# Patch products in plain fp32 with positions by a one-hot matmul, and the experts' two layers one tile apart

## The diff under test

Stage one. The patch products are done in plain fp32, one matmul for a chunk in place of three; the splits of patches and patch weights are gone. Position and bias, which were broadcast to 128 partitions and added by VectorE, become one more fp32r matmul into the same bank (a one-hot selector over the 16 positions, high and low part), and ScalarE copies the bank to `h_all`. Loads are put in another order, with the patch weights and the first half group ahead, the patches have more buffers, TensorE starts with 24 matmuls on a tile of ones, and the patches' products are spread between the setup and the ticks.

Stage two. Every engine's stream is cut in `first` (layer 1 and the split of the hidden values) and `second` (layer 2 and what follows it). TensorE does `first` of tile t+1, then `second` of tile t. Weights are split at an expert's end and for the expert after the next: VectorE does both parts of W1, ScalarE the high part of W2, GpSimd its low part. All of `b2` is loaded once.

```diff
+            sp.dma_start(tokw[:], tok_wt).then_inc(tok_in, 16)
+            for k in range(2):
+                v = slice(2 * k, 2 * k + 2)
+                sp.dma_start(px[0][:, v], xp[:, v]).then_inc(px_first[k], 16)
+                if k == 0:
+                    sp.dma_start(pa[:], pack_a.rearrange("(c p) n -> p c n", p=P)).then_inc(a_in, 16)
...
-                    for c in range(FC):
-                        for i, (x, w) in enumerate(((pxh, tokwh), (pxl, tokwh), (pxh, tokwl))):
-                            last = nc.tensor.matmul(bank_w[k][:, D * jj:D * jj + D], x[k][:, jj, c, :], w[:, c, :],
-                                                    start=(c == 0 and i == 0), stop=(c == FC - 1 and i == 2))
+                for c in range(FC):
+                    nc.tensor.matmul(o, px[g][:, 2 * k + jj, c, :], tokw[:, c, :], start=(c == 0), stop=False)
+                t = GS * g + 2 * k + jj
+                pe.wait_ge(pos_ready, 2)
+                last = nc.tensor.matmul(o, pos_sel[:, t:t + 1].to_broadcast([POS_ROWS, P]), pos_r[:],
+                                        start=False, stop=True)
...
+            pe.wait_ge(ones_ready, 1)
+            for _ in range(WARM):
+                nc.tensor.matmul(bank_g[:, 0:P], ones[:], ones[:], start=True, stop=True)
+            pe_tok(pe, 0, 0)
...
+            def expert(e, k, another, another_pair):
+                t0 = tile_of(eng, e)
+                t1 = tile_of(eng, e + 1, 1)
+                full = full_of(eng, e)
+                with eng.If(full > t0 + 1):
+                    with eng.Fori(t0 + 1, full) as t:
+                        first(t, e, k, SUB)
+                        second(t, e, k, SUB)
+                with eng.If(t1 > full):
+                    first(full, e, k, 1)
+                    second(full, e, k, SUB)
+                if another:
+                    first(t1, e + 1, 1 - k, SUB)
+                with eng.If(t1 > full):
+                    second(t1, e, k, 1)
+                with eng.If(full + 1 > t1):
+                    second(t1, e, k, SUB)
+                if another_pair:
+                    behind_all(e, k)
+
+            first(0, 0, 0, SUB)
+            behind_first()
+            pairs_of_experts(eng, expert)
...
-            def split_next(e, k, t0):
-                pool.wait_ge(w_high, 2 * e + 4)
-                split_low(nc.gpsimd, 1 - k)
+            def split_next(e, k):
+                pool.wait_ge(w_high, 2 * e + 2)
+                low_w2(nc.gpsimd, k)
...
+                low_x(t + 2)
+                for q in range(HC // 2):
                     v = slice(2 * q, 2 * q + 2)
                     dve.wait_ge(hid_ready, HC * (t + 1) + 2 * q + 2)
+                    if q < HC // 2 - 1:
+                        dve.wait_ge(pair_used, (HC // 2 - 1) * t + q + 1)
+                    else:
+                        dve.wait_ge(y_done, SUB * t + SUB)
+                    waited(dve, dve_waited)
                     nc.vector.tensor_copy(hh[:, v, 0:n], hid[:, v, 0:n]).then_inc(hh_ready, 1)
...
+            def split_w1(n, k):
+
+                dve.wait_ge(w_raw, 32 * n + 32)
+                waited(dve, dve_waited)
+                nc.vector.tensor_copy(w1h[k][:], w1raw[:]).then_inc(w_high, 1)
+                dve.wait_ge(w_high, 2 * n + 2)
+                waited(dve, dve_waited)
+                low_w1(nc.vector, k)
+
+            each_expert(dve, first, second, lambda: split_w1(1, 1), lambda e, k: split_w1(e + 2, k))
...
+            def second(after, e, k, subs):
+
+                for s in range(subs):
+                    pe.wait_ge(y2_ready, SUB * after + s + 1)
+                for c in range(HC):
+                    if c % 2 == 0:
+                        pe.wait_ge(hl_ready, HC // 2 * after + c // 2 + 1)
+                    for s in range(subs):
                         nc.tensor.matmul(bank_y[s][:], hh[:, c, P * s:P * s + P], w2hl[k][:, c, :],
                                          start=(c == 0), stop=False)
```

More of the change, by code:

```diff
@@ L127, in attention @@
         h_all = sb("h_all", [P, STEPS, D])
[L128 to L139, removed]
+        tokw = sb("tokw", [P, FC, D])
+        tokb, pos_s = sb("tokb", [POS_ROWS, D]), sb("pos_s", [POS_ROWS, D])
+        pos_r, pos_sel = sb("pos_r", [POS_ROWS, D], F32R), sb("pos_sel", [POS_ROWS, T_IMG], F32R)
+        px_a, px_b = (sb(f"px{i}", [P, GS, FC, P]) for i in range(2))
+        px_raw = raw[:, 0:GS * FC * P].rearrange("p (s c b) -> p s c b", s=GS, c=FC)
+        px = [px_a[:], px_b[:], px_raw, px_a[:]]
         pa, pqk, pb = (sb(name, [P, DC, n]) for name, n in (("pa", W_A_END), ("pqk", W_QK_END), ("pb", W_B_END)))
@@ L329, in _ @@
         def _(pool):
-            nc.gpsimd.memset(ones[:].bitcast(F32), 1.0).then_inc(pool_const, 1)
+            nc.gpsimd.memset(ones[:].bitcast(F32), 1.0).then_inc(ones_ready, 1)
+            nc.gpsimd.memset(bias_col[:], 0.0).then_inc(pool_const, 1)
+            nc.gpsimd.memset(pad[:], 0.0).then_inc(pad_ready, 1)
             nc.gpsimd.memset(rsq[:], -0.5).then_inc(pool_const, 1)
@@ L334, in _ @@
             nc.gpsimd.memset(sel[1][:, GS, :], 0.0).then_inc(pool_const, 1)
-            nc.gpsimd.memset(bias_col[:], 0.0).then_inc(pool_const, 1)
-            nc.gpsimd.memset(pad[:], 0.0).then_inc(pad_ready, 1)
+            pool.wait_ge(pos_in, 64)
+            nc.gpsimd.tensor_tensor(pos_s[:], pos_s[:], tokb[:], ALU.add).then_inc(pos_step, 1)
+            pool.wait_ge(pos_step, 1)
+            nc.gpsimd.tensor_copy(pos_r[:], pos_s[:]).then_inc(pos_step, 1)
+            pool.wait_ge(pos_step, 2)
+            low = slice(POS_LOW, POS_ROWS)
+            nc.gpsimd.tensor_tensor(pos_r[low], pos_s[low], pos_r[low].bitcast(F32), ALU.subtract
+                                    ).then_inc(pos_ready, 1)
             pool.wait_ge(pad_ready, 1)
             pool.wait_ge(consts_in, 16)
+            pool.wait_ge(pos_ready, 1)
+            nc.gpsimd.tensor_copy(pos_sel[:], cst[0:POS_ROWS, C_POS:C_POS + T_IMG]).then_inc(pos_ready, 1)
+            pool.wait_ge(pos_ready, 2)
             nc.gpsimd.tensor_copy(pad[:, :, D], cst[:, C_TOK + STEPS:C_TOK + STEPS + PAD // P]).then_inc(pad_ready, 1)
[L340 to L347, removed]
+            pool.wait_ge(pool_const, 5)
             for i in range(2):
@@ L470, in _ @@
         def _(act):
[L471 to L479, removed]
+            act.dma_start(alpha[:], alphas.partition_broadcast(P)).then_inc(alpha_in, 16)
+            act.dma_start(tokb[:], tok_b.partition_broadcast(POS_ROWS)).then_inc(pos_in, 16)
+            for k in range(POS_ROWS // T_IMG):
+                act.dma_start(pos_s[T_IMG * k:T_IMG * k + T_IMG, :], pos).then_inc(pos_in, 16)
+            act_tok(act, 0, 0)
+            act_tok(act, 0, 1)
             act_ln1(act, 0, 0)
+            act_tok(act, 1, 0)
             act_xt(act, 0)
-            px_high_part(act, 2, 1)
-            act_ln1(act, 1, 1)
+            act_tok(act, 1, 1)
             def tick(g, par):
@@ L491, in tick @@
                     act_query(act, g, 3, bank_p[2], q1_s, q1_scaled, q1_used)
+                if isinstance(g, int) and g + 1 < IMG_GROUPS:
+                    act_ln1(act, g + 1, 1 - par)
+                if isinstance(g, int) and g == 0:
+                    act_tok(act, 2, 0)
+                    act_query(act, g, 4, bank_p[0], q2_s, q2_scaled, q2_used)
                 if not isinstance(g, int) or 2 <= g <= GROUPS + 1:
@@ L495, in tick @@
                     act_xt(act, g + 1)
-                if not isinstance(g, int) or g < GROUPS:
+                if not isinstance(g, int) or 1 <= g < GROUPS:
                     act_query(act, g, 4, bank_p[0], q2_s, q2_scaled, q2_used)
@@ L499, in tick @@
                     act_exp(act, g - 2)
-                if isinstance(g, int) and g == 0:
-                    for k in range(2):
-                        px_high_part(act, 3, k)
                 if isinstance(g, int) and g + 2 < IMG_GROUPS:
                     act_factors(act, g)
-                if not isinstance(g, int) or g + 2 < GROUPS:
+                    if g == 0:
+                        act_tok(act, 2, 1)
+                    else:
+                        act_tok(act, 3, 0)
+                        act_tok(act, 3, 1)
+                if not isinstance(g, int) or IMG_GROUPS <= g + 2 < GROUPS:
                     act_ln1(act, g + 2, par)
@@ L739, in tick @@
                     dve_forward(dve, g)
+                if isinstance(g, int) and g == 0:
+                    dve.wait_ge(txt_in, 16)
+                    dve_stats1(dve, 2)
+                    dve_inverse(dve, g)
                 if not isinstance(g, int) or 1 <= g <= GROUPS:
@@ L832, in _, with pe_tok @@
                     nc.vector.tensor_copy(tie_idx[:], tie_dest[:, v, :].squeeze(1)).then_inc(tie_copied, 1)
-        def pe_tok(pe, g):
-            pe.wait_ge(tokw_low, 1)
-            for k in range(2):
-                pe.wait_ge(px_low[g // 2], 2 * (g % 2) + k + 1)
-                if g == 1:
```

(135 more changed lines are left out.)

299 lines of the change are left out of this document (118 added, 181 removed).

## The program it belongs to

```python
# 128 images -> 16 patches of 768 numbers each, 256 features, + 32 text rows of 256
p = x.reshape(B, C, NP, PS, NP, PS).transpose(0, 1, 2, 4, 3, 5)
p = p.transpose(0, 2, 3, 1, 4, 5).reshape(B, NP * NP, IN_FEAT)
h = jnp.einsum('bnf,of->bno', p, W) + b + pos_emb           # fp32
h = jnp.concatenate([h, txt], axis=1)                       # [128, 48, 256]
h = h + attention(layernorm(h))     # products with cumulative sums along the 48 steps
x2 = layernorm(h)
gate = jnp.einsum('bsd,de->bse', x2, W_gate)                # 8 experts, the best 2 kept
kth = jax.lax.top_k(gate, 2)[0][..., -1:]
mask = jax.nn.softmax(jnp.where(gate >= kth, gate, -jnp.inf), axis=-1)
hid = jax.nn.relu(jnp.einsum('bsd,edh->bseh', x2, W1) + b1)  # 256 -> 1024, layer 1
y = jnp.einsum('bseh,ehd->bsed', hid, W2) + b2               # 1024 -> 256, layer 2
h = h + (y * mask[..., None]).mean(axis=-2)
```

## Baseline

| | us |
|---|---|
| Median of 3 runs (range) | 963.26 (961.96 to 965.98) |
| The profiled execution's own time | 965.74 |
| Its span | 963.9 |
| TensorE matmul busy | 839.7 (87%) |
| VectorE busy | 588.4 (61%) |
| GpSimd busy | 449.2 (47%) |
| ScalarE busy | 394.2 (41%) |
| First list tile lands, experts' work starts | 306.48 |
| Layer 1 of one full tile to layer 1 of the next | 11.76 |
| The same over a change of weights (two tiles), eight times | 27.2 to 28.3 |
| Transposes of the first group start | 39.76 |
| Patch products, distance of one fp32r matmul to the next | 0.12 |
| Granted TensorE clock, mean of the span | 0.923 of full |
| Granted clock from 75 to 100 us, 150 to 200 us, 500 to 600 us | 0.60, 1.00, 0.98 |

### Its profile

How to read it: one execution, slowest core, us unless ns; L and a number is a source line. 1 busy time by engine, 2 the same in 40 slices (tenths; PEclk the granted TensorE clock), 3 DMA queues, 4 the chain that set the end, 5 groups by cost and what they waited for, 6 DMA issues and landing times.

```text
span 963.9 us, 19123 instructions
## 1 busy us (share of the span) xinstructions
PE 839.7 (87%) x5548; PEld 758.3 (79%) x5549; DVE 588.4 (61%) x1348; ACT 394.2 (41%) x931; POOL 449.2 (47%) x419
## 2 busy tenths in 40 slices
PE   5884879999622999989999998999999899899893
PEld 4773758777521989989989998988999899899893
DVE  5637678878540675675575567558555755656652
ACT  2422447766320433434444443434434344344341
POOL 1614257777770353553373346337334633633633
PEclk9995989989555999999999999999999999999997
DMA  8900013332353225223422522352252252152221
GB/s 345 391 2 23 23 68 135 123 114 107 125 161 127 39 48 134 45 44 69 113 43 49 133 44 33 51 141 31 46 147 46 33 137 45 35 140 42 41 50 22
DMA packets 53855, 85.43 MB, mean 89 GB/s; under 512 B 5313, under 2 KB 45377, under 8 KB 53057
## 3 DMA queue, kind: packets, MB, share of 16 engines
q1 hardware_dynamic: 32736, 56.85, 17.6%
q0 software_dynamic: 19584, 26.67, 16.4%
q10 hardware_dynamic: 1504, 1.56, 0.6%
HBM read 49.67 MB, written 35.38 MB: 88 GB/s over the span
## 4 chain that ended last, share of the span: by engine, by line
PE 58%; DVE 6%; issue 3%; DMA 1%; ACT 1%; DVEq 0%; SPq 0%; POOL 0%; POOLq 0%; ACTq 0%
PE bank L1291 26%; PE bank L1302 20%; PE bank L1304 10%; DVE y L1253 4%; PE bank L1272 2%; DVE hh L1232 1%; DVE hl L1237 1%; ACT y L1199 0%; DMA out<-y,meta_i 0%; DMA xe<-expert_lists 0%; DVEq L1078 0%; SPq L1057 0%; DVE xl L1217 0%; DVEq L1236 0%; ACT xh L1171 0%
## 5 line engine op out<-in xcount | busy, mean ns | idle before, releaser
L1302 PE MATMUL bank<-w2hl,hh 128*128 128x512 f32 x800 | 297.0, 411 | 19.8 <-DVE hl L1237 18.9
L1152 POOL DMA_INDIRECT out<-y,meta_i x104 | 174.1, 1674 | 257.7 <-DVE y L1253 234.2
L1291 PE MATMUL bank<-xh,w1h 128*128 128x256 f32 (+1 forms) x832 | 234.6, 282 | 4.1 <-issue 2.5
L1291 PE MATMUL bank<-xl,w1h 128*128 128x256 f32 (+1 forms) x832 | 235.6, 283 | 0.0
L1291 PE MATMUL bank<-xh,w1l 128*128 128x256 f32 (+1 forms) x832 | 235.0, 282 | 0.0
L1304 PE MATMUL bank<-w2hl,hl 128*128 128x256 f32 x800 | 228.4, 286 | 0.0
L1190 ACT ACTIVATE hid<-bank,b_s 128x256 f32<-128x256 f32 (+1 forms) x416 | 170.4, 464 | 139.4 <-PE bank L1291 133.5
L1302 PEld LDWEIGHTS bank<-w2hl,hh 128*128 128x128 f32 x800 | 155.4, 194 | 58.6 <-DVE hl L1237 25.2
L1291 PEld LDWEIGHTS bank<-xh,w1h 128*128 128x128 f32 x832 | 158.4, 190 | 7.6 <-issue 5.7
L1291 PEld LDWEIGHTS bank<-xh,w1l 128*128 128x128 f32 x832 | 157.7, 190 | 0.0
L1291 PEld LDWEIGHTS bank<-xl,w1h 128*128 128x128 f32 x832 | 157.2, 189 | 0.0
(11 more groups left out here) (158 smaller groups left out, 1126.5 us busy)
## 6 DMA issues: line engine op xcount, KB each, us to landing
xe<-expert_lists SPq DMA_DIRECT2D x53, 265.0 KB, 2.8
w1raw<-in_w SPq DMA_DIRECT2D x9, 1024.0 KB, 5.3
w2raw<-in_w SPq DMA_DIRECT2D x9, 1024.0 KB, 7.8
px<-in_xp SPq DMA_DIRECT2D x4, 1536.0 KB, 10.5
out<-h_all SPq DMA_DIRECT2D x12, 512.0 KB
h_all<-in_txt SPq DMA_DIRECT2D x1, 4096.0 KB, 19.8
out<-y,meta_i POOLq DMA_INDIRECT x104, 3.8
h_all<-in_pos SPq DMA_DIRECT2D x1, 1536.0 KB, 19.4
```

Of the source, the lines that this page charges most:

```text
L1152: nc.gpsimd.indirect_dma_start(out=out, out_offset=bass.IndirectOffsetOnAxis(ap=meta_i[:, s:s + 1], axis=0), in_=y[:, s, :], in_offset=Non ...
L1291: last = nc.tensor.matmul(bank_s[c // 2][:, TILE * (c % 2):TILE * (c % 2) + n], w[:, d, P * c:P * c + P], x[:, d, 0:n], start=(d == 0 and ...
L1302: nc.tensor.matmul(bank_y[s][:], hh[:, c, P * s:P * s + P], w2hl[k][:, c, :], start=(c == 0), stop=False)
```

## Forecast, written ahead of the run

The prediction took the experts' stage as bound by TensorE, with stalls at weight changes, and the start by the chain of setup, splits and patches: 963 - 20 (experts) - 13 (start) = 930 us, range 916 to 946.

## On the chip

New time over old: 0.965, so faster.

The changed kernel takes 929.89 us (median of 4 runs, 929.74 to 930.08) against 963.84 us before, measured again beside it: a ratio of 0.965, with a 95% interval of 0.9633 to 0.9667. It is 34 us faster.

What follows compares the result with a forecast made beforehand.

Steps and rivals of the forecast that it cites:

- the 20 forecast: Experts' stage: 35 us of stalls, less 10 left and 5 for filling and draining, so 20 us less.
- 6 us of slack: Experts' stage, weight changes: layers a tile apart give hidden values some 6 us of layer 1 as slack; most stalls go.
- the spacing: Experts' stage: layer 1 and layer 2 of a tile run a tile apart, expected to remove most of each stall.
- 1.5 us are left at each of seven places: Experts' stage, weight changes: GpSimd's 4.75 us can still fall on VectorE's hidden splits, leaving 10 us of stall.
- Filling and draining: Experts' stage, start and last layer 2: TensorE waits for input and for VectorE, some 5 us with the clock's drop.
- Every tile may wait: Slower end, experts' stage: VectorE splits hidden values later; 0.8 us on 52 tiles, fp32 cost unhidden, 975 us; slower 0.03.
- 8 us are won at the first key projection: First stage: no split stands ahead and patch products begin near 8 us, so 8 us are gained at the first projection.
- free the first ticks: First stage: VectorE, ScalarE and GpSimd lose patch work where the clock was at 0.60; 5 us more gained.
- The forecast of 13 us: First stage: 8 us at the first key projection and 5 more over the first ticks, 13 us gained.
- Plain fp32 costs 0.48 us a product against 0.36: First stage, patch products on TensorE: 0.12 us more than three fp32r ones, times 96 is 11.5 us.

## Review

### Why the prediction was right or wrong

The kernel was forecast at 930 us, a gain of 33 us, and took 929.89. That the number came so close is luck: the experts' stage gave 24.7 us for the 20 forecast and the start 11.2 us (8.4 on the mean of all traces) for 13, errors that go in opposite directions, and in each half a reason was wrong.

The main cause of the outcome is that GpSimd no longer makes both low parts of the next expert's weights beside VectorE. With W1's low part moved to VectorE and nothing else changed, the kernel before went from 962.6 to 944.7 us. With it moved back, the changed kernel went to 966.1 us, and all 34 us were gone. Plain fp32 patch products without their splits are the second part: by themselves they took the kernel before from 962.6 to 952.7 us. Each low part took GpSimd 4.6 to 5.0 us, and VectorE operations that read only SBUF and came while one ran ended just behind it: 0.42 us became 4.72. The two in a row held up VectorE, and layer 2 waited for the split hidden values, eight times, 18.9 us together. Behind such a wait the clock fell too: 0.83 of full from 500 to 510 us of the kernel before, where a wait of 2.23 us had ended at 500.03, and 1.00 in the 10 us on either side. With that and with layer 2 at VectorE's pace the eight changes of weights cost 35 us.

The Trainium skill, page "SBUF — State Buffer", section "Who interferes with whom", says that GpSimd shares one port pair with VectorE, as an exclusive lock. A VectorE instruction in a two-port mode contends for it, and whoever issues first has the pair for the whole instruction while the other is fully blocked. One with two SBUF inputs contends with a GpSimd instruction that reads SBUF. One with at most one SBUF input outside those modes doesn't contend. The traces agree: the cast out of SBUF (4.72 us for 0.42) and the subtraction of two SBUF tiles (4.97 for 0.69) were held, and an operation with one input from a bank took its 0.48 us in the middle of GpSimd's 4.62.

- "With the layers a tile apart the hidden values have some 6 us of slack, and GpSimd holds one low part, not two; most of each stall goes." The stalls did go, but this is the step that failed in its weights. The forecast named the halving of GpSimd's work without a price, led with the spacing, and took VectorE's new share as a cost. With both low parts on GpSimd the new experts' stage takes 667.5 us, more than the 657.4 and 655.0 us of the old one, and TensorE waits 4.2 to 4.3 us at six places. Moving W1's low part alone takes 17.1 to 19.7 us off the old stage, and the new order then 4.9 more (637.8 to 632.85 on the mean of two traces each). With the old first stage even that is missing: the new experts' stage took 641.1 us. No run separates the spacing from the other edits of the new order.
- Why 6 us of slack were not enough: VectorE may split the last pair of hidden values only when TensorE has ended the layer 2 before (390.47 us in the changed kernel), and TensorE comes to the next layer 2 at 396.52 us. In these 6.05 us VectorE has 2 us of its own to do, the last pair and the emptying of the two banks, so that about 4 us are free (an estimate from these rows). One GpSimd operation adds 4.3 us to VectorE's work there, and TensorE waits 0.32 us; two in a row add 8.3 us (a cast of 4.51 us for 0.43 and a subtraction of 4.89 for 0.69), and it waits 4.31.
- "1.5 us are left at each of seven places, 10 us." Oversized: four waits of 0.3 to 0.35 us in the trace, 1.3 us together, and 2.8 us by the distance between tiles. The held cast comes last of the four pairs and is done as TensorE gets there. Where VectorE started 3.5 us late, 2.76 us of wait did come back.
- "Filling and draining cost 5 us with the clock's drop." Too small: TensorE waited 2.80 us ahead of the second tile and 2.22 us ahead of the last layer 2, 5.0 us without the clock. That was 0.87 from 305 to 310 us and 0.90 to 320 us, some 1.6 us more (an estimate from these two); in the kernel before it was back at 1.00 ten us after its first tile's start. By difference it is about 8 us: the changes of weights got 13 us cheaper beside W1's low part moved alone, and the stage 4.9. The experts' stage came to 24.7 us less, for 20.
- "Every tile may wait, since VectorE splits hidden values only after layer 1", the forecast's way to a slower end: full tiles follow each other every 11.76 us, as before. Its sum of 975 us doesn't come out either: 0.8 us on 52 tiles is 41.6 us, which makes 972 us from 930, and 983 with the 11.5 us of plain fp32.
- "8 us are won at the first key projection." Wrong place and wrong size: it starts at 50.57 us, 6.3 us later than before. TensorE does four of the eight half groups' products ahead of it, as before, and pays for plain fp32: eight steps of six products, some 0.1 us more for each. The first patch product starts at 9.85 us, not near 8. The gain comes behind it: the first output of the loop was added 3.9 us earlier (75.18 for 79.06), the second 10.2 us earlier (96.65 for 106.88).
- "Splits off ScalarE, VectorE and GpSimd free the first ticks." Right, and it is most of the stage's gain. With that edit alone the kernel before had GpSimd busy 5.7 us and not 12.1 from 75 to 100 us, and a clock of 0.93 and not 0.60. Of the stage's edits plain fp32 by itself brings the first list tile's transposes from 304.8 us (mean of three traces) to 298.0 (two), and the whole new stage to 296.4 (three): 6.8 of 8.4 us. The rest of that stage's changes, the load order, the matmuls on a tile of ones, the one-hot positions and the spreading, share 1.6 us, which was not taken apart. The forecast of 13 us was too high.
- "Plain fp32 costs 0.48 us a product against 0.36." It costs 0.46: twelve records, two to a product, take 2.76 us. The Trainium skill, page "FP8 and Floating Point Precision", section "TensorE Precision Notes", says that true fp32 goes through the array in four passes. This trace agrees: 0.46 us against 0.12 us for one fp32r matmul of the same 256 columns, 3.8 times.

What stays open: the kernel before with W1's low part on VectorE and plain fp32 patch products, and nothing else, reached 939.0 us, and the whole change 927.6 us on the same chip. Of these 11.4 us the traces place 4.9 us in the experts' stage and some 0.7 at the start (297.1 us, and 296.4 on the mean of three); the rest is in executions that were not traced. And with the old first stage the new experts' stage took 641.1 us, 8.4 us more than with the new one, with VectorE late at two places for a reason that the profile doesn't show.

### What to carry to other kernels

Where an operation of an engine off the critical path stretches one of VectorE's, count the stretched operations before you reorder the pipeline, and compare them with the slack that the new order really leaves: moving one 4.6 us subtraction from GpSimd to VectorE, where it takes 2.3 us, was worth 18 us, and the new order without it made its stage 10 us longer. Read what a stall costs from the distance between tiles, not from the waits alone: 35 us against 18.9 here. A split that saves TensorE 0.1 us a product can cost more on the three engines that make it than it gives back, if TensorE is waiting there (plain fp32 products brought 9.9 us here). When a change has two edits aimed at one stall, run each alone; a sum that comes out right doesn't show which one did it.

### What the runs showed of the hardware that was not expected

- The order with the layers a tile apart was slower with both low parts on GpSimd: a GpSimd block of 9.4 us (4.7 + 4.7) fits into neither order, and a tile apart it held up two operations of one split of the hidden values (4.51 and 4.89 us) and made the whole stage 10 us longer (667.5 us for 657.4).
- The low part of W1 took VectorE 2.29 us by itself and 6.68 us when GpSimd's operation (4.59 us) began just before it, at the start of the experts' stage.
- VectorE was 3.50 and 3.15 us late at two changes of weights, waiting for nothing that the profile shows, when the new experts' stage ran behind the old first stage; the wait of TensorE that followed was 2.76 and 2.75 us, and its clock was 0.83 in the 10 us from 650 us.
